# Eight-core transformer block: rows widened by a product, spreading matrix made on chip, the closing norm split around the root, queues reordered

### What does this kernel compute?

```python
x = L0_attn_hidden_states                       # (16, 256, 128) f32, two sequences per core
xn = layernorm(x)
x = x + attn0(xn) + ffn0(xn)                    # layer 0
xn = layernorm(x)
x = x + attn1(xn) + ffn1(xn)                    # layer 1

# attn0: 16 heads of 8; softmax((q k' + q rel') / sqrt(8)) v, rel = dist_emb[clip(r - l, -64, 8) + 64]
# ffn0:  n = norm(xn)*g1 + be1; y = xn + n + (n @ mix_w + mix_b); n2 = norm(y)*g2 + be2
#        8 experts, silu, F = 512, top 2 by softmax(n2 @ router_w); y + sum(gate * expert(n2))
# attn1: 16 heads of 8, plain softmax attention
# ffn1:  out1 = norm(xn + attention(xn))*ln1_g + ln1_b; 8 experts, gelu, top 2
#        norm(out1 + sum(gate * expert(out1)))*ln2_g + ln2_b
```

### What does the change do?

Five constant rows (biases and gains, 2.5 KB) are no longer broadcast from HBM to 128 partitions: they are loaded as one row, multiplied by a column of ones on TensorE (`widen_rows`) and copied out of PSUM by ScalarE (`take_rows`). The spreading matrix is no longer loaded; GpSimd copies it out of the identity in two casts. The load of `cols` moves from ScalarE's queue to SyncE's. The closing norm of layer 1 subtracts the mean and multiplies by the gain in one operation (`centre_acc`) that does not need the root, and multiplies by the root and adds the rest in another (`norm_acc`). All five lists of steps but SyncE's are reordered, and TensorE's keeps no fill but the first, of nine instead of ten. The lists are long; the starts, the stretch with the idle products and the end are shown.

```diff
--- before.py
+++ after.py
     "tensor":
-        fill.10 turn_x.0 fill.2 q.0 v.0 k.0 turn_n1.0 k.1 q.1 spread.0 spread.1 fill.3 spread.2 fill.1 spread.3 fill.1
-        mix.0 fill.2 scores.0 scores.1 spread.4 scores.2 scores.3 turn_max.0 spread.5 turn_max.1 spread.6 subtract.0
-        subtract.1 spread.7 scores.4 scores.5 turn_x.1 scores.6 scores.7 turn_hid.0 values.0 k.2 turn_max.2 up.0
...
-        turn_values.9 score.8 score.9 values.11 v.4 turn_values.10 fill.2 turn_values.11 values.12 turn_ao.2 score.10
-        score.11 turn_values.12 o.2 fill.1 score.12 qk.4 score.13 values.13 score.14 score.15 turn_hid.2 values.14
-        turn_values.13 logits.2 turn_values.14 up.32 v.5 values.15 fill.4 up.33 turn_values.15 qk.5 fill.5 most.16
...
-        turn_gates.3 up.57 b2.3 up.58 down.56 up.59 down.57 up.60 up.61 up.62 up.63 turn_values.23 down.58 down.59
-        down.60 down.61 down.62 down.63 turn_ao.5 o.5
+        fill.9 widen_rows.0 turn_x.0 v.0 q.0 k.0 k.1 turn_n1.0 q.1 spread.0 spread.1 spread.2 spread.3 mix.0 scores.0
+        scores.1 scores.2 scores.3 spread.4 turn_max.0 spread.5 subtract.0 turn_max.1 spread.6 scores.4 turn_hid.0
+        scores.5 subtract.1 up.0 spread.7 scores.6 turn_max.2 values.0 scores.7 logits.0 turn_values.0 up.1 subtract.2
...
+        turn_most.3 score.6 turn_values.8 values.9 score.7 values.10 turn_values.9 turn_x.3 score.8 score.9 qk.4
+        values.11 turn_values.10 score.10 score.11 turn_values.11 values.12 turn_ao.2 score.12 score.13 o.2 values.13
+        score.14 turn_values.12 v.4 values.14 turn_values.13 turn_hid.2 score.15 turn_values.14 logits.2 up.32 values.15
+        v.5 most.16 most.17 up.33 qk.5 most.18 up.34 turn_values.15 most.19 up.35 down.32 up.36 down.33 most.20 most.21
...
+        down.51 up.55 down.52 down.53 down.54 down.55 turn_gates.3 up.56 up.57 b2.3 up.58 up.59 up.60 up.61 up.62 up.63
+        down.56 down.57 down.58 down.59 down.60 down.61 down.62 down.63 turn_ao.5 o.5
     "scalar":
-        copy_wq.0 take_x.0 high_q.0 high_k.0 take_n1.0 high_k.1 high_q.1 exp.0 exp.1 take_x.1 take_hid.0 take_values.0
+        copy_wq.0 take_rows.0 take_x.0 high_q.0 high_k.0 high_k.1 take_n1.0 high_q.1 exp.0 take_hid.0 exp.1 hidden.0
     "vector":
-        var_x.0 norm_x.0 var_n1.0 norm_n1.0 bias0.0 take_v.0 q_low.0 k_low.0 var_x.1 mask_spread.0 mask_spread.1
-        mask_spread.2 mask_spread.3 add_mix.0 q_low.1 partial_max.0 partial_max.1 mask_spread.4 partial_max.2
+        var_x.0 norm_x.0 var_n1.0 norm_n1.0 bias0.0 take_v.0 q_low.0 k_low.0 k_low.1 mask_spread.0 mask_spread.1
+        mask_spread.2 mask_spread.3 q_low.1 add_mix.0 partial_max.0 partial_max.1 partial_max.2 var_x1.0 minus_max.0
...
-        add_o.5 norm_acc.3
+        add_o.5 centre_acc.3 norm_acc.3
     "gpsimd":
-        root.0 copy_wk.0 root.1 far.0 spread_copy.0 gain_n1.0 place.0 mask.0 mask.1 half_b1.0 root.2 mask.2 shift.0
+        place.0 spread_copy.0 root.0 copy_wk.0 far.0 root.1 mask.0 mask.1 gain_n1.0 half_b1.0 mask.2 shift.0 root.2
...
             x = a["L0_attn_hidden_states"].rearrange("b (t p) d -> p (b t) d", p=P)
             load(sp, x0_loaded, X[:, 0:T, :], x[:, 0:T, :])
             load(sp, wq_loaded, wq_once[:, :, :].rearrange("p g c -> p (g c)"), a["L0_attn_Wq"])
+            load(sp, cols_loaded, cols[:, :], a["cols"])
+            load(sp, rows_loaded, rows_once[:, :], a["rows"][0:FIRST_ROWS].rearrange("(o r) d -> o (r d)", o=1))
             load(sp, mix_loaded, mixw[:, :], a["L0_ffn_mix_w"])
-            load(sp, rows_loaded, rows[:, 0:FIRST_ROWS, :], a["rows"][0:FIRST_ROWS].partition_broadcast(P))
             load(sp, rel_loaded, far[:, :], a["far"])
             load(sp, rel_loaded, toep[:, :], a["toep"])
             load(sp, x1_loaded, X[:, T:, :], x[:, T:, :])
...
         def _(act):
             load(act, eye_loaded, eye[:, :], a["eye"])
             load(act, wk_loaded, wk_once[:, :, :].rearrange("p g c -> p (g c)"), a["L0_attn_Wk"])
-            load(act, cols_loaded, cols[:, :], a["cols"])
-            load(act, spread_loaded, spread_once[:, :], a["spread"])
             load(act, wv_loaded, wv[:, 0, :], a["L0_attn_Wv"])
             load(act, const_loaded, const[:, :], a["const"])
 
...
                 elif what == "high_k":
                     att, pair = divmod(i, 2)
                     take_high(projected(att, "k", pair), att, pair, ks, bk, k_proj, k_taken)
+                elif what == "take_rows":
+                    act.wait_ge(rows_widened, 1)
+                    act.activation(rows[:, 0:4, :], score[0][:, 512:1024].rearrange("p (r d) -> p r d", r=4), ACT.Copy)
+                    act.activation(rows[:, 4, :], down_bank[:, 0:D], ACT.Copy).then_inc(rows_ready, 1)
                 elif what == "copy_wq":
                     act.wait_ge(wq_loaded, counts[wq_loaded])
                     act.activation(wq[:, :, :].rearrange("p g (h c) -> p g h c", h=GH),
...
                     root()
                 elif what == "gain_n1":
                     if i == 0:
-                        pool.wait_ge(rows_loaded, counts[rows_loaded])
+                        pool.wait_ge(rows_ready, 1)
                     gain(i, n1[:, i], "L0_ffn_g1", "L0_ffn_be1", n1_turned, n1_gained, n1_ready)
                 elif what == "gain_hid":
                     if i == B:
...
                     gain(i, acc[:, i % B], "L1_ffn_ln1_g", "L1_ffn_ln1_b", hid_turned, hid_gained, hid_ready)
                 elif what == "spread_copy":
 
-                    pool.wait_ge(spread_loaded, counts[spread_loaded])
-                    pool.tensor_copy(spread[0:2 * GD, :, :], spread_once[:, :].rearrange("p (h c) -> p h c", h=GH)
-                                     ).then_inc(spread_ready, 1)
-                    pool.wait_ge(spread_ready, 1)
+                    pool.wait_ge(eye_loaded, counts[eye_loaded])
+                    for half_ in range(2):
+                        own = slice(half_ * GD, (half_ + 1) * GD)
+                        pool.tensor_copy(spread[own, :, :].rearrange("p h (r d) -> p h r d", d=HD),
+                                         eye[own, own].rearrange("p (h d) -> p h d", d=HD).unsqueeze(2).broadcast_to(
+                                             (GD, GH, RHO, HD))).then_inc(spread_ready, 1)
+                        pool.wait_ge(spread_ready, half_ + 1)
                 elif what == "shift":
                     if i == 0:
                         pool.wait_ge(const_loaded, counts[const_loaded])
...
                     by_token(xT[:, SEQUENCE_OF[i], :], wv[:, WEIGHTS_OF[i], :], v_proj)
                 elif what == "spread":
                     if i == 0:
-                        pe.wait_ge(spread_ready, 1)
+                        pe.wait_ge(spread_ready, 2)
+                        pe.wait_ge(rows_ready, 1)
                         pe.wait_ge(zero_ready, 1)
                     spread_queries(*divmod(i, GH))
                 elif what == "turn_n1":
...
                     scores(i)
                 elif what == "turn_max":
                     turn_max(i)
+                elif what == "widen_rows":
+
+                    pe.wait_ge(rows_loaded, counts[rows_loaded])
+                    one = ones[0:1, :].bitcast(f32)
+                    pe.matmul(score[0][:, 512:1024], one, rows_once[:, 0:4 * D], start=True, stop=True)
+                    pe.matmul(down_bank[:, 0:D], one, rows_once[:, 4 * D:], start=True, stop=True).then_inc(rows_widened, 1)
                 elif what == "subtract":
                     if i == 0:
                         pe.wait_ge(shift_ready, 1)
...
                 elif what == "take_v":
                     if i == 0:
                         v.wait_ge(vp_ready, 2)
-                        v.wait_ge(rows_loaded, counts[rows_loaded])
+                        v.wait_ge(rows_ready, 1)
                     elif i == B:
                         v.wait_ge(more_rows_loaded, counts[more_rows_loaded])
                     take_v(i)
...
                     norm(tiles(xn[:, b]), n1[:, b]).then_inc(n1_normed.sem, 1)
                 elif what == "bias0":
                     if i == 0:
-                        v.wait_ge(rows_loaded, counts[rows_loaded])
+                        v.wait_ge(rows_ready, 1)
 
                     v.wait_ge(xT_out.sem, xT_out.at(i, 1))
                     plus(res[:, b], batch(i), row("L0_attn_bo"))
...
                     add_product(o_proj, i, dst, dst)
                 elif what == "var_acc":
                     spread_of(tiles(acc[:, b]), 1e-6)
+                elif what == "centre_acc":
+                    g = rows[:, ROWS.index("L1_ffn_ln2_g"), :]
+                    for t in range(T):
+                        last = v.scalar_tensor_tensor(n1[:, b, t, :], acc[:, b, t, :], mv[:, t, 0:1], g, ALU.subtract, ALU.mult)
+                    link(last)
                 elif what == "norm_acc":
-                    link(norm(tiles(acc[:, b]), n1[:, b]))
```

(115 more changed lines are left out.)

20 lines of the change are left out of this document (removed).

### What does the profiler show before the change?

How to read it: one execution, slowest core, us unless ns; L and a number is a source line. 1 busy time by engine, 2 the same in 40 slices (tenths; PEclk the granted TensorE clock), 3 DMA queues, 4 the chain that set the end, 5 groups by cost and what they waited for, 6 DMA issues and landing times.

```text
span 280.7 us, 6295 instructions; the slowest of 8 cores (276.3 to 280.7 us)
## 1 busy us (share of the span) xinstructions
PE 257.7 (92%) x2387; PEld 216.9 (77%) x2387; DVE 189.9 (68%) x474; ACT 157.8 (56%) x309; POOL 62.2 (22%) x70
## 2 busy tenths in 40 slices
PE   6478799999999989999999999989999999999991
PEld 4367678898978879868887876777788777989990
DVE  3388998997877668798999963458887114264224
ACT  2140258472742654768427687992335999992530
POOL 6276551341552332051000020400000003000000
PEclk9889799999999999999999999999999999999998
DMA  4889898000000000045100000131300000000000
GB/s 97 251 225 278 150 289 262 2 2 0 1 2 2 0 2 0 2 154 164 60 2 19 2 21 0 77 116 75 112 4 19 21 2 2 2 0 19 4 0 19
DMA packets 13516, 17.27 MB, mean 62 GB/s; under 512 B 2016, under 2 KB 8560, under 8 KB 13488
## 3 DMA queue, kind: packets, MB, share of 16 engines
q1 hardware_dynamic: 12688, 16.50, 20.5%
q10 hardware_dynamic: 800, 0.39, 0.5%
HBM read 14.00 MB, written 2.36 MB: 58 GB/s over the span
## 4 chain that ended last, share of the span: by engine, by line
PE 73%; DVE 10%; DMA 6%; ACT 4%; issue 3%; SPq 1%; POOL 1%; ACTq 1%; DVEq 0%; POOLq 0%
PE up_bank L1065 13%; PE down_bank L1084 10%; PE value_bank L1084 9%; PE score L1065 6%; PE score L916 5%; PE value_bank L983 4%; DMA wv<-in_L_attn_Wv 3%; PE small L848 3%; PE score L1017 3%; PE score L957 3%; PE value_bank L976 3%; PE score L1031 2%; PE score L903 2%; DVE pm L1276 2%; PE small L840 2%
## 5 line engine op out<-in xcount | busy, mean ns | idle before, releaser
L593 ACT ACTIVATE probs<-score 128x1024 f32<-128x1024 f32 x48 | 47.7, 1023 | 17.8 <-PE score L957 13.7
L1065 PE MATMUL up_bank<-hidT,w 128*128 128x256 f32 x176 | 46.9, 389 | 0.8 <-ACT half_up L568 0.4
L1316 DVE TENSOR_REDUCE most<-score 128x4 f32<-128x1024 f32 x32 | 38.1, 1221 | 5.3 <-PE score L1017 3.8
L715 POOL TENSOR_TENSOR rstd<-ve,half 128x2 f32<-128x2 f32 x12 | 8.6, 720 | 148.6 <-DVE ve L1216 148.5
L568 ACT ACTIVATE half_up<-up_bank,half_b 128x256 f32<-128x256 f32 x64 | 26.9, 474 | 24.4 <-PE up_bank L1065 22.1
L1065 PEld LDWEIGHTS up_bank<-hidT,w 128*128 128x128 f32 x176 | 30.2, 190 | 6.3 <-ACT half_up L568 1.8
L1084 PE MATMUL down_bank<-w,hT 128*128 128x128 f32 x256 | 32.9, 277 | 0.0
L1084 PE MATMUL value_bank<-w,hT 128*128 128x128 f32 x256 | 32.8, 277 | 0.0
L1084 PEld LDWEIGHTS down_bank<-w,hT 128*128 128x128 f32 x256 | 31.1, 192 | 1.5 <-issue 0.2
L1084 PEld LDWEIGHTS value_bank<-w,hT 128*128 128x128 f32 x256 | 30.9, 192 | 1.1
L1395 DVE SCALAR_TENSOR_TENSOR hT<-tanh_up,half_up 128x512 f32<-128x512 f32 x32 | 22.4, 705 | 3.7 <-ACT tanh_up L576 2.9
(11 more groups left out here) (174 smaller groups left out, 415.0 us busy)
## 6 DMA issues: line engine op xcount, KB each, us to landing
w<-in_L_ffn_w SPq DMA_DIRECT2D x2, 1024.0 KB, 11.5
w<-in_L_ffn_We SPq DMA_DIRECT2D x2, 1024.0 KB, 12.0
by_head<-halves SPq DMA_DIRECT2D x4, 512.0 KB, 2.9
ks<-by_head SPq DMA_DIRECT2D x12, 128.0 KB, 2.7
qs<-by_head SPq DMA_DIRECT2D x12, 128.0 KB, 2.7
qs<-mostT SPq DMA_DIRECT2D x4, 128.0 KB, 2.6
rows<-in_rows SPq DMA_DIRECT2D x1, 448.0 KB, 6.4
rows<-in_rows SPq DMA_DIRECT2D x1, 320.0 KB, 9.5
```

What stands on the lines that cost most here:

```text
L593: act.activation(probs[:, x % KEPT, :], src[:, :], ACT.Exp, scale=SCALE).then_inc(probs_ready.sem, 1)
L1065: last = pe.matmul(hidden_bank(i)[:, (ft % 2) * L:(ft % 2 + 1) * L], w1[:, layer_of(f), e, ft * P:(ft + 1) * P], hidT[:, f % B, :], start= ...
L1316: v.tensor_reduce(most[:, att % 2, :, PAIR * jp:PAIR * jp + PAIR, g].rearrange("p t e -> p e t"), score_of(("most", m)).rearrange("p (e t ...
```

### What were the times without the change?

| | |
|---|---|
| time, three runs | 283.22 us median (280.69 to 283.96) |
| profiled execution's own time | 282.46 us |
| its span, slowest core (5) of 276.3 to 280.7 | 280.7 us |
| busy: TensorE / VectorE / ScalarE / GpSimd | 257.7 / 189.9 / 157.8 / 62.2 us |
| TensorE busy, 0 to 10, 10 to 20, 20 to 30 us | 6.18, 6.46, 7.35 us |
| mean granted TensorE clock, 0 to 10, 10 to 20, 20 to 30 us | 1.00, 0.83, 0.97 |
| mean granted TensorE clock, 45 to 260 us | 1.00 |
| DMA busy share, 0 to 10, 10 to 20, 20 to 30, 30 to 45 us | 0.51, 0.89, 0.91, 0.97 |
| TensorE busy, 160 to 180 and 180 to 200 us | 18.83, 18.09 us |

### What did the forecast say?

The prediction took TensorE, busy 92% of the span, to bound the kernel. It summed 3 + 2.5 + 0.9 = 6.4 us off 283.2, giving 277.0 us, range 271.5 to 282.5.

### What happened to the run time?

New time over old: 1.0067, so slower.

The changed kernel is slower, by a little: it took 1.0067 times the time of the kernel before (95% interval 1.0046 to 1.0088).

What follows compares the result with a forecast made beforehand.

Steps and rivals of the forecast that it cites:

- the front: Start of the kernel: weights land earlier, so the first score product moves from 22.46 us to near 19.5, 3 us gained.
- the middle: TensorE's 24 idle products go: 1.5 us for fourteen of them and 1 us for the wait behind the last ten.
- The root's delay: GpSimd's first root, at 4.85 us before, starts some 2.5 to 3 us later, behind clearing vz and two casts.
- The route to a slower kernel: Later root and row product delay projections, idle TensorE gets a lower clock, queues stall: 286 us; 0.09 chance of slower.
- The premise on idle time: TensorE is busy 92% of the span; nearly all its idle time lies in the first 30 us and after its last product.
- The sign of the idle products: Removing TensorE's 24 idle products makes the kernel faster; 1.5 us counted for fourteen, the last ten win nothing alone.
- The tail: After TensorE's last product: a 0.44 us multiplication and a 0.42 us addition go, centring hides beside the root, 0.9 us gained.

### Why was the prediction wrong?

The forecast was 277 us, from a front shortened by 3 us, a middle by 2.5 and a tail by 0.9. The kernel became 0.67% slower. The step that failed is the front: instead of 3 us gained at the first product of the attention scores, 2.4 us were lost there (22.1 us against 19.7, medians of the eight cores). In ratios, the forecast was 0.978 and the measurement 1.0067, some 8 us apart: 2.4 us of it go with the place of the first root, about 3 with a gain of the front that most cores never had to give, about 1 with the middle, and the rest stays open.

**The main cause is the first root on GpSimd.** The change put the clearing of the buffer vz and two casts ahead of it. It then starts at 7.7 us instead of 4.8 and the first transpose on TensorE at 9.8 instead of 6.6 (medians; later on every core). With only the clearing and the casts put behind GpSimd's first steps again, the changed kernel took 0.9981 times the kernel before (0.9957 to 1.0005) instead of 1.0067, a difference of 0.0086, or 2.4 us of 282; and the kernel before with only the clearing moved ahead of the root took 1.0071 (1.0031 to 1.0111). So the place of these steps makes the loss, and undoing it unmakes it. Of the 1.0071 a part arose late in the profiled execution, where the core that ended last waited 2.9 us near 190 us and then ran at the low clock.

**The root's delay was seen, its price was not.** The prediction named a root 2.5 to 3 us late, and it came 2.9 us late. It still let the projections run without a hole from about 10 us, and its sum held nothing for a lower clock. They ran without large holes but at half speed: four 128x256 products took 1.91 us instead of 1.03 to 1.10, behind a wait of 2.62 us. With six idle products (products whose result nobody reads) put into that wait, and the root as late as in the changed kernel, they took 1.03 us again on seven of eight cores, and the first score product came at 19.7 instead of 22.1. The whole kernel then took 1.0024 times the kernel before (0.9989 to 1.0060): on the eighth core the products still took 1.91 us, and that core ended last, 4 us behind the next. A wait on a stage's first input was paid once as delay and once as clock. The route to a slower kernel was described in the prediction, late root and lower clock in the front, and was given a chance of 0.09.

The Trainium skill (TensorE: Matmul & The Clock Gate, What's actually happening) says that TensorE's clock stands at one of two levels, by how busy it has been. The trace agrees: 1.91 against 1.03 us for the same products in the front, 2.08 against 1.13 in a second slow stretch near 193 us on one core, nearly twice in both.

**A second delay, hidden behind the first.** VectorE's addition to the variances, on 128x2 elements, took 0.17 us with GpSimd idle, and 1.38 to 1.79 us on the eight cores while GpSimd cleared vz; it ended with the clearing, at 5.9 us. The Trainium skill (SBUF — State Buffer, Who interferes with whom) says that a VectorE tensor_scalar in a two-port mode and a GpSimd instruction share a port pair, which whoever starts first holds for its whole length; the trace agrees, on core 2 by 1.79 us with an end at 5.92, against 4.10 + 1.81 = 5.91 for the clearing, though no row shows the mode that the addition ran in. In this kernel the root stands behind the clearing on GpSimd anyway, so this costs nothing more.

**The 3 us of the front were read off an unusual core.** They came from the first score product at 22.46 us and a wait of 3.43 us for the value projection's weights. That core was the slowest of its execution; its weights landed last, at 12.2 us, where the value projection began between 8.7 and 10.4 us on the other seven, and its last expert product ended 3.0 us behind the median. On the median core the first score product already came at 19.7 us, and the prediction put it at 19.5 after the change. Even with the root put right it came at 19.9. The widening (the product that spreads the five rows) stands ahead of the first transpose, which came at 8.0 us against 6.6; that it takes what the earlier weights give is likely, but was not tried alone.

**The premise on idle time was too strong.** Not nearly all of TensorE's idle time lay in the first 30 us and after its last product: of 23.0 us on the core it was read from, 10.0 and 5.3 did, two thirds.

**The middle.** The sign of the idle products was right: putting the 24 of the middle back made the changed kernel slower, 1.0117 against 1.0067, about 1.4 us of the 2.5 foretold. In the stretch that holds them, every core took 0.5 to 0.7 us longer than the three cores of the changed kernel whose clock fell there, and 1.8 us longer than the five whose clock stayed full. Part of their time fell into waits that had to be waited out anyway: with the old order and without them, 1.33 us of products and a wait of 1.3 to 1.5 us became a wait of 3.18 us on one core.

**The tail** held: from the last expert product to the end 6.8 us before and 5.9 after, 0.9 us as foretold.

**What stays open.** With the root put right, tail and idle products together should give 0.9 + 1.4 = 2.3 us, or 0.992; measured was 0.998, with 0.9957 to 1.0005. The new order is not shown to be at fault: the changed code with the old order of the lists and only the first nine idle products took 1.0003 (0.9965 to 1.0041). Two places show in the trace of the kernel with the root put right. On four cores TensorE was slow from the widening on (2.07 us for products that took 1.12 to 1.17 on the others), and the first score product came at 20.6 to 20.9 us, against 18.5 to 19.1. And near 130 us four cores waited 1.1 to 1.7 us for a transfer, where the longest such wait in the changed kernel was 0.9 us, so that part of the time won in the front was given back. The widening ahead of the transpose, the lower clock of these two kernels, and the nine idle products between the steps of the front, which also went and for which the prediction's sum has no term, were not tried alone.

### What carries over to other kernels?

Preparation that is not needed soon (here the clearing of a buffer that is first filled at 128 us) goes behind the first step of the critical chain, on whatever engine it stands: in a kernel of 280 us, the clearing ahead of the first root came with a loss of 0.7%. Before a wait is priced from one core's row, read the same row on the other cores; the profiled core is the slowest, and its wait may be the very reason. When a change lets TensorE wait, price the products behind the wait at the low clock as well. And look at every core for such a stretch: with six idle products in the first wait seven cores gained, but the one that stayed slow ended last and set the time.

### What was not expected of the hardware?

The mean clock in a row can miss a low stretch at the start. In the changed kernel with the root put right, the profile of core 5 gives a granted clock of 1.00 for both 0 to 10 and 10 to 20 us, yet the widening took 2.07 us there against 1.17 on core 2, and its projections 1.91 us:

```profile
6.12 2.07 PE L1172 MATMUL score<-rows_once,ones 1*128 1x512 f32 x2
...
10.87 1.91 PE L862 MATMUL score<-xT,wq 128*128 128x256 f32 x4
```

The products' own lengths tell the level where the clock's column does not.
